# Layer 1's attention logits built on VectorE from source scores spread by DMA

**Profile.** How to read it: one execution, slowest core, us unless ns; L and a number is a source line. 1 busy time by engine, 2 the same in 40 slices (tenths; PEclk the granted TensorE clock), 3 DMA queues, 4 the chain that set the end, 5 groups by cost and what they waited for, 6 DMA issues and landing times.

```text
span 369.1 us, 9297 instructions
## 1 busy us (share of the span) xinstructions
PE 355.5 (96%) x2882; PEld 347.7 (94%) x2882; DVE 326.1 (88%) x890; ACT 329.7 (89%) x1221; POOL 325.5 (88%) x623
## 2 busy tenths in 40 slices
PE   7898999999999999999999999999999999999982
PEld 7788999999999999999999999999999999999871
DVE  3986789899999989999998999999898999989895
ACT  2498999999999999999999999999999999999951
POOL 3787999999999999999999999999999999977971
PEclk9899999999999999999999999999999999999996
DMA  7632212333222232332213333222133211111012
GB/s 259 226 115 75 71 30 74 99 102 101 78 87 57 83 101 99 101 102 73 73 67 93 102 99 101 98 75 70 65 99 101 72 59 59 49 40 55 33 59 85
DMA packets 19856, 32.19 MB, mean 87 GB/s; under 512 B 2272, under 2 KB 6880, under 8 KB 19808
## 3 DMA queue, kind: packets, MB, share of 16 engines
q1 hardware_dynamic: 19104, 30.42, 26.0%
q10 hardware_dynamic: 704, 1.18, 0.9%
HBM read 23.20 MB, written 8.39 MB: 86 GB/s over the span
## 4 chain that ended last, share of the span: by engine, by line
PE 86%; DVE 5%; ACT 2%; issue 2%; DMA 2%; POOL 1%; POOLq 0%; DVEq 0%; ACTq 0%
PE ps_xl L584 24%; PE ps_xl L609 23%; PE ps_u L632 14%; PE ps_pT L578 7%; PE ps_z L645 7%; PE ps_l L605 7%; PE ps_l L639 2%; PE ps_z L653 2%; DMA w<-in_W_dram 2%; DVE prod L422 1%; ACT prob L341 1%; ACT lrelu L335 1%; DVE masked L465 1%; DVE resid L504 1%; DVE xl L440 0%
## 5 line engine op out<-in xcount | busy, mean ns | idle before, releaser
L276 POOL TENSOR_TENSOR hT_lo<-hT,hT_hi 128x256 fp32r<-128x256 f32 x128 | 92.7, 744 | 15.6 <-ACT hT_hi L346 15.4
L341 ACT ACTIVATE prob<-lrelu,negmax 128x128 f32<-128x128 f32 x256 | 102.4, 415 | 1.5 <-DVE negmax L481 1.5
L263 POOL TENSOR_SCALAR attn<-prob,rden 128x128 f32<-128x128 f32 x256 | 90.8, 371 | 2.8 <-DVE rden L497 2.8
L335 ACT ACTIVATE lrelu<-ps_z,xl 128x128 f32<-128x128 f32 x256 | 73.2, 374 | 7.5 <-PE ps_z L645 5.9
L632 PE MATMUL ps_u<-attn1T,xl 128*128 128x128 f32 x512 | 67.8, 275 | 0.0
L632 PEld LDWEIGHTS ps_u<-attn1T,xl 128*128 128x128 f32 x512 | 62.2, 192 | 0.3 <-DVE hT L476 0.2
L268 POOL TENSOR_SCALAR masked<-mask,xl 128x128 f32<-128x128 f32 x64 | 50.1, 783 | 8.6 <-DVE xl L437 8.6
L609 PE MATMUL ps_xl<-w_hi,hT_hi 128*128 128x258 f32 x256 | 53.2, 330 | 1.0 <-DVE xl L437 1.0
L341 ACT ACTIVATION_READ_ACCUMULATOR prob<-lrelu,negmax 128x1 f32 x256 | 53.8, 210 | 0.0
L504 DVE SCALAR_TENSOR_TENSOR resid<-ps_l,rden,x_sb 128x256 f32<-128x256 f32 x64 | 31.0, 484 | 24.6 <-PE ps_l L605 24.4
L251 POOL TENSOR_TENSOR xT_lo<-xT_sb,xT_hi 128x256 fp32r<-128x256 f32 x64 | 47.2, 737 | 2.1 <-DVE w_lo L554 1.9
(11 more groups left out here) (67 smaller groups left out, 846.2 us busy)
## 6 DMA issues: line engine op xcount, KB each, us to landing
xT_sb<-in_xT_dram SPq DMA_DIRECT2D x32, 256.0 KB, 2.7
x_sb<-in_x_dram SPq DMA_DIRECT2D x32, 256.0 KB, 2.7
out_dram<-y_sb SPq DMA_DIRECT2D x32, 256.0 KB, 2.2
adj_sb<-in_adj_dram SPq DMA_DIRECT2D x32, 128.0 KB, 2.1
w1T<-in_W1T_dram SPq DMA_DIRECT2D x1, 512.0 KB, 4.0
w<-in_W_dram ACTq DMA_DIRECT2D x1, 512.0 KB, 5.6
w<-in_W_dram SPq DMA_DIRECT2D x1, 512.0 KB, 7.7
att_all<-in_att_b_dram ACTq DMA_DIRECT2D x1, 384.0 KB, 8.7
```

The costliest lines, as they stand in the source:

```text
L263: last = nc.gpsimd.tensor_scalar(attn1[:, g % 3, h], prob1[:, g % 2, h], rden1[:, g % 3, h:h + 1], 1.0, ALU.mult, ALU.mult)
L276: last = nc.gpsimd.tensor_tensor(hT_lo[:, g % 2, heads], hT[:, g % 2, heads], hT_hi[:, g % 2, heads].bitcast(F32), ALU.subtract)
L335: last = nc.scalar.activation(lrelu1[:, g % 3, h], ps_z1[:, h, :], ACT.Prelu, bias=xl[:, g % LR, h // HH, target:target + 1], alpha=NEG_SLOPE)
L341: return nc.scalar.activation(prob1[:, b, h], lrelu1[:, g % 3, h], ACT.Exp, bias=negmax1[:, b, h:h + 1], accum_out=den1[:, b, h:h + 1])
```

**Old kernel.**

- time, median of 3: 372.51 us (371.24 to 372.61)
- profiled execution: 371.33 us, span 369.1 us, granted TensorE clock 0.987
- busy, share of the span: PE 96%, ACT 89%, DVE 88%, POOL 88%
- chain that ended last: PE 86%, DVE 5%, ACT 2%, issue 2%, DMA 2%
- PE, logits transposes (L645): 256
- DVE, masked source scores (L465): 64, 662 ns each
- ACT, leaky ReLU of layer 1 (L335): 256, 374 ns each
- POOL, masked scores of layer 2 (L268): 64, 783 ns each
- POOL, low part of xT (L251, 256 columns): 64, 737 ns each
- DMA: 32.19 MB, mean 87 GB/s

**Task.**

```python
def gat_layer(x, mask, W, a_src, a_dst, bias, concat):
    B, N, _ = x.shape
    H, F = a_src.shape
    xl = (x @ W).reshape(B, N, H, F)
    asrc = jnp.einsum('bnhf,hf->bnh', xl, a_src)
    adst = jnp.einsum('bnhf,hf->bnh', xl, a_dst)
    e = jax.nn.leaky_relu(asrc[:, :, None, :] + adst[:, None, :, :], NEG_SLOPE)
    e = jnp.where(mask[..., None], e, NEG_INF)
    attn = jax.nn.softmax(e, axis=1)
    out = jnp.einsum('bsdh,bshf->bdhf', attn, xl)
    if concat:
        out = out.reshape(B, N, H * F)
    else:
        out = out.mean(axis=2)
    return out + bias
...
mask = (adj > 0) | jnp.eye(N, dtype=bool)[None]
h = jax.nn.elu(gat_layer(x, mask, W1, att_src1, att_dst1, b1, concat=True))
h = gat_layer(h, mask, W2, att_src2, att_dst2, b2, concat=False)
...
x = _layernorm(x + h)
```

**Change tried.** VectorE copies the four source scores of a graph to SBUF; one DMA puts them into a table in DRAM, and a second reads the table back, broadcast to all partitions (2 KB to each). The mask itself is transposed once by TensorE. VectorE then makes the logits of each head in one operation: the spread source scores plus the target score plus the turned mask. ScalarE does one leaky ReLU for all four heads. On GpSimd the masked scores of layer 2 are made by a `tensor_tensor` operation instead of a `tensor_scalar`. The order of the work in every engine's step is rewritten, and the pipeline is one step longer at either end.

```diff
...
@@ -87,7 +87,11 @@
         xT_lo = sb("xT_lo", [P, RING, KC, P], F32R)
         xl = sb("xl", [P, LR, HG, GW])
 
-        masked1 = sb("masked1", [P, 2, H, P])
+        score_table = nc.dram_tensor("score_table", (B, P, H), F32, kind="Internal").ap()
+        score = sb("score", [P, 3, H])
+        score_rows = sb("score_rows", [P, 3, P, H])
+        logit1 = sb("logit1", [P, 2, H, P])
+
         masked2 = sb("masked2", [P, 2, P])
         lrelu1 = sb("lrelu1", [P, 3, H, P])
         negmax1 = sb("negmax1", [P, 2, H])
...
@@ -188,7 +195,7 @@
         rstd_done = sem("rstd_done")
 
 
-        FIRST, STEPS = -2, B + STORE
+        FIRST, STEPS = -3, B + STORE
 
         def live(g):
             return 0 <= g < B
@@ -218,12 +225,21 @@
                 sp.wait_ge(y_done, q * PAIR + PAIR)
                 sp.dma_start(out[q], y_sb[:, slot * PAIR:slot * PAIR + PAIR, :]).then_inc(y_out[slot], 16)
 
+            def spread_scores(g):
+                sp.wait_ge(scores_done, g + 1)
+                sp.dma_start(score_table[g], score[:, g % 3]).then_inc(table_in, 16)
+                sp.wait_ge(table_in, 16 * (g + 1))
+                sp.dma_start(score_rows[:, g % 3].rearrange("p n h -> p (n h)"),
+                             score_table[g].rearrange("n h -> (n h)").partition_broadcast(P)).then_inc(rows_in[g % 3], 16)
+
             def step(t):
+                if live(t):
+                    spread_scores(t)
                 if t % PAIR == 0 and live(t + 3 * PAIR):
                     load_xT(t // PAIR + 3)
                     load_adj(t // PAIR + 3)
-                if t % PAIR == 0 and live(t - 4):
-                    load_x((t - 4) // PAIR)
+                if t % PAIR == 0 and live(t - 6):
+                    load_x((t - 6) // PAIR)
                 if (t - STORE) % PAIR == PAIR - 1 and live(t - STORE):
                     store((t - STORE) // PAIR)
 
@@ -265,8 +281,8 @@
 
             def mask_scores2(g):
                 pool.wait_ge(xl2_done, g + 1)
-                nc.gpsimd.tensor_scalar(masked2[:, g % 2], mask[:, g % MR], xl2[:, g % 3, DO:DO + 1], 0.0,
-                                        ALU.add, ALU.add).then_inc(masked2_done, 1)
+                nc.gpsimd.tensor_tensor(masked2[:, g % 2], mask[:, g % MR], xl2[:, g % 3, DO:DO + 1].broadcast_to([P, P]),
+                                        ALU.add).then_inc(masked2_done, 1)
 
             def low_h(g):
 
@@ -283,22 +299,22 @@
             def step(t):
                 if live(t + 1):
                     low_x(t + 1)
+                if (t - 11) % PAIR == PAIR - 1 and live(t - 11):
+                    deviations((t - 11) // PAIR)
+                if live(t - 8):
+                    mask_scores2(t - 8)
+                if live(t + 2):
+                    high_x(t + 2)
                 if live(t - 4):
                     normalise(t - 4)
-                if (t - 11) % PAIR == PAIR - 1 and live(t - 11):
-                    deviations((t - 11) // PAIR)
-                if live(t + 2):
-                    high_x(t + 2)
                 if live(t - 6):
                     low_h(t - 6)
-                if 2 <= t < 2 + H:
+                if 1 <= t < 1 + H:
                     pool.wait_ge(w2_hi_ready, 1)
-                    low_w2(slice(t - 2, t - 1), slice(0, DO))
-                if t == 2 + H:
+                    low_w2(slice(t - 1, t), slice(0, DO))
+                if t == 1 + H:
                     pool.wait_ge(w2_hi_ready, 2)
                     low_w2(slice(0, H), slice(DO, W2C))
-                if live(t - 7):
-                    mask_scores2(t - 7)
 
             nc.gpsimd.memset(ones[:], 1.0).then_inc(consts_ready, 1)
             nc.gpsimd.memset(masked_all[:], MASKED).then_inc(consts_ready, 1)
@@ -328,13 +344,8 @@
                                      alpha=NEG_SLOPE).then_inc(lrelu2_done, 1)
 
             def leaky1(g):
-                act.wait_ge(xl_done, g + 1)
-                act.wait_ge(z1_made, g + 1)
-                for h in range(H):
-                    target = HH * F + HH + h % HH
-                    last = nc.scalar.activation(lrelu1[:, g % 3, h], ps_z1[:, h, :], ACT.Prelu,
-                                                bias=xl[:, g % LR, h // HH, target:target + 1], alpha=NEG_SLOPE)
-                last.then_inc(lrelu1_done, 1)
+                act.wait_ge(logit1_done, g + 1)
+                nc.scalar.activation(lrelu1[:, g % 3], logit1[:, g % 2], ACT.Prelu, alpha=NEG_SLOPE).then_inc(lrelu1_done, 1)
 
             def exp_head(g, h):
                 b = g % 2
@@ -370,28 +381,28 @@
                 nc.scalar.activation(expu[:, g % 2], ps_u[:, :, :], ACT.Exp, bias=minus_one[:, 0:1]).then_inc(expu_done, 1)
 
             def step(t):
+                if live(t - 5):
+                    attn1T_out(t - 5)
+                if live(t - 6):
+                    high_h(t - 6)
+                if live(t - 3):
+                    exp1_first(t - 3)
+                if live(t - 9):
+                    prob2T_out(t - 9)
+                if live(t - 8):
+                    leaky2(t - 8)
                 if live(t - 3):
                     exp1_last(t - 3)
                 if live(t - 5):
                     expu_out(t - 5)
+                if live(t - 2):
+                    leaky1(t - 2)
                 if live(t - 8):
                     exp2(t - 8)
-                if live(t - 4):
-                    attn1T_out(t - 4)
-                if live(t - 1):
-                    leaky1(t - 1)
-                if live(t - 5):
-                    high_h(t - 5)
-                if live(t - 2):
-                    exp1_first(t - 2)
-                if live(t - 8):
-                    prob2T_out(t - 8)
-                if live(t - 7):
-                    leaky2(t - 7)
-                if t == 1:
+                if t == 0:
                     act.wait_ge(w2_in, 16 * 2)
                     nc.scalar.copy(w2_hi[:, :, 0:DO], w2[:, :, 0:DO]).then_inc(w2_hi_ready, 1)
-                if t == 5:
+                if t == 4:
                     act.wait_ge(w2_scores_ready, 2 * H)
                     nc.scalar.copy(w2_hi[:, :, DO:W2C], w2[:, :, DO:W2C]).then_inc(w2_hi_ready, 1)
 
@@ -457,13 +468,21 @@
                 nc.vector.scalar_tensor_tensor(mask[:, g % MR], adj_sb[:, g % RING], 0.0, mask_table[:],
                                                ALU.is_le, ALU.mult).then_inc(mask_done, 1)
 
-            def mask_scores1(g):
-                source = ps_xl[:, :, HH * F:HH * F + HH].unsqueeze(3).broadcast_to([P, HG, HH, P])
-                every_head = mask[:, g % MR].unsqueeze(1).unsqueeze(1).broadcast_to([P, HG, HH, P])
-                dve.wait_ge(mask_done, g + 1)
+            def scores(g):
                 dve.wait_ge(xl_made, g + 1)
-                nc.vector.tensor_tensor(masked1[:, g % 2].rearrange("p (j h) n -> p j h n", j=HG), source, every_head,
-                                        ALU.add).then_inc(masked1_done, 1)
+                nc.vector.tensor_copy(score[:, g % 3].rearrange("p (j h) -> p j h", j=HG),
+                                      ps_xl[:, :, HH * F:HH * F + HH]).then_inc(scores_done, 1)
+
+            def logits1(g):
+                dve.wait_ge(xl_done, g + 1)
+                dve.wait_ge(mask_turned, g + 1)
+                dve.wait_ge(rows_in[g % 3], 16 * (g // 3 + 1))
+                for h in range(H):
+                    target = HH * F + HH + h % HH
+                    last = nc.vector.scalar_tensor_tensor(logit1[:, g % 2, h], score_rows[:, g % 3, :, h],
+                                                          xl[:, g % LR, h // HH, target:target + 1], ps_mask[:],
+                                                          ALU.add, ALU.add)
+                last.then_inc(logit1_done, 1)
 
             def invert2(g):
                 b = g % 2
@@ -505,40 +524,41 @@
                                                ALU.mult, ALU.add).then_inc(resid_done, 1)
 
             def step(t):
+                if live(t - 3):
+                    max1(t - 3)
+                if live(t - 10):
+                    moments_begin(t - 10)
+                if live(t + 3):
+                    make_mask(t + 3)
+                if live(t - 10):
+                    moments_end(t - 10)
+                if live(t - 12):
+                    layer_norm(t - 12)
                 if t == 7:
                     layer2_bias()
                 if live(t - 7):
                     xl2_out(t - 7)
+                if live(t):
+                    scores(t)
+                    xl_out(t)
+                if t == 0:
+                    dve.wait_ge(w2_in, 16 * 2)
+                if 0 <= t < H:
+                    layer2_scores(t)
+                if live(t - 2):
+                    logits1(t - 2)
+                if live(t - 8):
+                    max2(t - 8)
                 if live(t - 9):
                     invert2(t - 9)
-                if live(t - 12):
-                    layer_norm(t - 12)
```

(78 more changed lines are left out.)

**Forecast.** TensorE bounds the old 5.30 us step, VectorE the new: 5.16 to 5.48 us, less 0.1 to 0.3 us returned, about 5.10 us. Gaining 13 us over 64 steps, less 3 us at the ends, gives 362 us, range 350 to 378.

**Outcome.** Run time went up by 25.4%.

The changed kernel takes 467.3 us (median of 4, 464.84 to 472.14) against 371.88 us before: a ratio of 1.254, 95% interval 1.247 to 1.261. It is 95 us slower. An execution that ran over 1.5% longer than the fastest of its kernel, as the one of 472.14 us did, counts for the median and not for the ratio.

A forecast was written before the change was run, and what follows sets the result against it.

The forecast's parts named there:

- TensorE gets three transposes less, its step falls to 4.95 us: TensorE: three of four transposes leave, about 0.35 us, so its own step falls from 5.30 to 4.95 us.
- The forecast of a 5.10 us step: Whole kernel, steady part: one graph about every 5.10 us instead of 5.30, 0.20 us times 64, 13 us gained.
- The two transfers have nearly two steps, and should stay off the path: Score transfers between scores and logits: nearly two steps of time for them, so no cost to the step expected.
- Four logits operations at 0.19 to 0.27 us each: VectorE: four 128-column operations sized from the mask operation; with copy, less one removed operation, they add 0.25 to 0.57 us.
- Less GpSimd work returns 0.1 to 0.3 us of VectorE's waiting: VectorE beside GpSimd: part of its busy time is waiting, and shorter GpSimd work should return 0.1 to 0.3 us.
- The rival of the prediction: VectorE: logits cost 0.27 us or more, GpSimd returns nothing; step 5.48 us, about 386 us; slower had chance 0.23.

**Why the prediction was wrong.**

The kernel became slower by 25.4%, and the main cause is the two score transfers of every graph together with SyncE's waits for them: with both left out, and everything else kept, the kernel took 386.24 to 396.28 us, a ratio of 1.046 to the time before, so they account for 20.9 of the 25.4 points (some 20 if that kernel's longer executions are counted). The second cause is the stride with which VectorE reads the spread scores: with the transfers left out, reading neighbouring numbers instead took the time on to 358.97 us, 0.966 of the time before, another 8.0 points. What remains of the change, one turned mask in place of four transposes, one leaky ReLU, the new order, is worth 3.4% in the other direction. These shares are those of taking the causes away in this order; with the transfers still in place, reading neighbouring numbers changed nothing (423.05 against 422.12 us).

- **"TensorE gets three transposes less, its step falls to 4.95 us."** Borne out as far as it can be seen: with both causes gone TensorE and VectorE are full together, 49.8 of 50 us, in a step of 5.03 us, so TensorE's own is at most that. The forecast of a 5.10 us step was close, for a kernel without the two causes.
- **"The two transfers have nearly two steps, and should stay off the path."** This is the step that failed. It looked at who waits for the scores, and there it was right: the logits waited 1.8 us in all. It did not look at what else SyncE has to issue. SyncE issues the loads, the stores and now the score transfers, in the order of its program and into one queue. In each step it now waits for VectorE's scores of that step and then for the table to land (179.7 and 136.1 us in all), and the store stands behind these waits. Before, every store left SyncE 0.03 us after the layer norm that filled its buffer; now it left a median of 16.7 us after it. The 256 KB broadcast in front of it in the queue added 1.5 us: it landed after 3.6 us instead of 2.2 us. The layer norm that reuses the buffer, three steps of VectorE later, came before the store had landed and waited 56.8 us in all, on VectorE, now the engine with the longest list (without the transfers it was busy 49.67 of 50 us, TensorE 46.11). With the store put ahead of the broadcast alone it left 15.1 us after its layer norm and landed in 2.1 us; the wait fell to 16.3 us and the time to 430.8 us. With the store put ahead of both score transfers it left 11.1 us after its layer norm and landed in 5.9 us; the wait fell to 13.2 us and the time to 423.05 us. With the transfers and their waits left out it left after 0.03 us, landed in 2.0 us, and nothing waited for it.
- **Why moving the store did not bring the rest.** In the other direction the table's 2 KB stand behind the bulk transfers. With the store first and the scores read as neighbours, one table write was issued behind 1152 KB and the broadcast that depended on it left 5.6 us later; the store itself landed in a median of 6.1 us. VectorE's wait for the store came back to 32.4 us although its own work was shorter. Besides, VectorE's busy time was 383.5 us with the store first and 364.7 us without the transfers, for nearly the same list: the mask averaged 561 against 352 ns and the layer norm 508 against 425 ns, which over 64 graphs is 18.7 of the 18.8 us. Both are operations that GpSimd can hold up (a layer norm took 0.39 us beside an idle GpSimd and 1.03 us beside a busy one, a mask operation 2.30 us beside three GpSimd operations and 0.28 us in other steps); that VectorE meets GpSimd more often because its waits shift it is likely, and was not tried by itself.
- **"Four logits operations at 0.19 to 0.27 us each."** Mis-sized: they start 0.35 us apart, 1.48 us for the four (the copy of the scores took the 0.15 us estimated). Part is the stride of 16 bytes, 434 ns against 335 ns for one operation. The mask from SBUF instead of PSUM left the shortest at 415 ns, so the PSUM operand is not the cause. Why 335 ns, and not the 270 ns of the mask operation, was not tried apart; the two differ, among other things, in the target score that is read through a pointer. The Trainium skill, "SBUF — State Buffer", section "Specifications (TRN2)", says that SBUF wants two or more accesses in each 16-byte line for full bandwidth; four-byte numbers 16 bytes apart have one, and the trace agrees with that, by the 0.1 us of each operation.
- **"Less GpSimd work returns 0.1 to 0.3 us of VectorE's waiting."** The return is there only when nothing else disturbs the step: in the window from 200 to 300 us the layer norm averaged 592 ns and the mask 334 ns before, and 381 and 277 ns without transfers and stride, 0.27 us a step together; in the changed kernel they took 659 and 519 ns. That the shorter work on GpSimd is what returned it, and not the new order, was not tried.
- **The rival of the prediction** (the logits cost 0.27 us or more, a step of 5.48 us, 386 us) had the second cause nearly right: without the transfers the step was 5.41 us and the median 392.67 us. That its number came so close is in part luck: its logits were too cheap, by 0.08 us each, and it let nothing come back from GpSimd, where the mask and the layer norm together were some 0.2 us a step shorter than before. It missed the first cause too.

What stays open: how the price of the transfers divides between SyncE's order and the queue. Neither a kernel that issues the store right behind its layer norm, two steps earlier in SyncE's order, was tried, nor one with the score transfers on a queue of their own.

**What to carry to other kernels.**

When a change adds transfers, ask first who issues them, what that engine must wait for to do so, and whose queue they enter. A wait in the issuing engine's program holds back everything behind it, also a store whose data have long been ready: here the stores went out a median of 16.7 us late. In the queue, a transfer that nobody waits for still delays the loads and stores behind it, and a small transfer whose landing somebody must wait for is itself delayed by the bulk in front. Two buffers for the output leave only so much room for such delays: before the change a buffer was refilled a median of 12.9 us after its store had landed, and that was used up. Let VectorE read spread values as neighbours: the stride of 16 bytes cost it 0.1 us in each operation of 128 columns.

**What the runs showed of the hardware.**

- In one queue, what was issued just before a transfer delayed its landing: a 256 KB store landed in a median of 2.0 us without the score transfers, 2.1 us ahead of the broadcast, 3.6 us behind it and 5.9 us in the kernel that issued it first in the step, behind the broadcast and the loads of the step before. A 2 KB write took from 1.4 to 6.9 us in the kernel that had the store first and read neighbouring scores.
- Whether GpSimd held up VectorE depended on the operands: the logits operation with one SBUF input and one PSUM input stayed within 420 to 458 ns, also in the 155 of 256 cases where a GpSimd operation ran beside it; with two SBUF inputs it went up to 875 ns, and every one over 443 ns ran beside a GpSimd operation. The Trainium skill, "SBUF — State Buffer", section "Who interferes with whom", says that a VectorE instruction with two SBUF inputs contends with a GpSimd instruction that reads SBUF, and one with a single SBUF input, outside the two-port modes, does not; both runs agree.
- On GpSimd the masked scores of layer 2 took a median of 767 ns as an operation with a scalar read through a pointer and 399 ns as one with two tensors, for the same 128 columns.
